# Scores of both attentions contracted over 32 rows, and the statistics of a context moved ahead of the scaling of the keys

## The chip, the cores and the metric

The kernel runs on one NeuronCore of one Trainium2 chip. The metric is the device time of one execution in microseconds (us). The kernel before takes 355.53 us, the median of three runs (354.77 to 355.6). Engines are named as the profile names them: PE (TensorE matmul), PEld (its weight load), DVE (VectorE), ACT (ScalarE), POOL (GpSimd), SP (the queue that issues the DMAs).

## The reference

Sixteen sequences of 64 latent rows and 256 context rows, both 256 wide, go through one cross-attention, one causal self-attention and a mixture of eight experts, with a residual around each.

```python
def xattn(Q, K, V, ...):           # Q = layernorm(x), K = V = context
    q = (layernorm(Q) * g + b) @ Wq      # 8 heads of 32 channels
    k = (layernorm(K) * g + b) @ Wk
    v = V @ Wv
    A = softmax(clip(q k^T / 16, -10000, 10000))
    O = layernorm(A v) * ln_g + ln_b
    return O + gelu(O @ Wo)
def attn(x):                       # 16 heads of 16 channels, causal
    q, k, v = split(x @ W_qkv + b_qkv)
    return softmax(mask(q k^T / 4)) v @ W_out + b_out
x = x + xattn(layernorm(x), ctx, ctx, ...)
x = x + attn(layernorm(x), ...)
x = x + ffn(layernorm(x), ...)     # 8 experts, each the 256 best tokens of 1024
```

## The kernel before

Two sequences form a pair: 128 latent rows fill the partitions. There are eight pairs, and each attention is a software pipeline of eight steps, one for each pair, written out by hand as one instruction list for each engine; every engine runs its own list in order and meets the others at semaphores. `schedule` writes steps 0 and 1, a loop for 2 to 5, and steps 6 and 7. Its flags tell what a step contains: `proj` (there is a next pair to project, steps 0 to 6), `ahead` (there is a pair after the next, steps 0 to 5), `post` (there is an earlier pair to finish, steps 1 to 7). After the two attentions come the search for the tokens of each expert and the experts themselves, which take the time from about 217 us on.

Step n of the cross-attention on TensorE (`xattn_step`, from L538): scores of pair n for channel group 0, transposes of the next queries, keys and values of pair n+1 (`keys_values`), scores for channel group 1, then the four transposes of the probabilities of pair n (`prob_transpose`) mixed with the two halves of `key_project` of pair n+1 and the transpose of the output of pair n-1, then `query_project` of pair n+1, `out_project` of pair n-1, and `values` of pair n. A channel group is 128 channels, or four heads. `scores` (L475) contracts over 64 rows, so over two heads at once; that the heads stay apart is the work of `bdq`, the queries in block-diagonal form, which `evac_q` (L938) writes with two instructions, each times a column of `head_scale`. Each matmul has 128 columns of weights (two heads times 64 queries) and 256 moving columns (the keys of one sequence), in float32; in the trace a float32 matmul is two records, so one call of `scores` is 8 records.

VectorE in a step (L993): `row_max` for the four quarters of the scores (a clip out of PSUM, L952, and a maximum, L954), `scale_k` twice (the keys of pair n+1 times the reciprocal deviation of their context row, L918), `evac_onT` (L958), `evac_q` of pair n+1 (L943), `query` of pair n+2 (L911), `ctx_stats` of pair n+2 (L901 to L906), then the normalisation of the output of pair n, which begins with the reciprocal of L1026 when `values` is done and ends at L1032; the next `row_max` follows it. The waits that matter: `query_project` and `out_project` need `evac_onT`, and the next `scores` need `evac_q` and the keys.

The reciprocal deviation of the context rows makes a round trip: `ctx_stats` gives the variance to POOL, which raises it to the power -1/2 (`key_rstd`, L1573, after `ctx_low`, L1577, in its list), SP writes it to DRAM (L316) and reads it back broadcast to all partitions (L321), and `scale_k` waits for the landing (`rstd_in`). `ctx_low` waits for `ctx_high` on ACT (L1352). In step 0 `ctx_high` of pair 2 stands at the end of ACT's list (L1397); from step 1 on `ctx_high` stands at the start. ACT's order towards the end of a step is exponentials of the last quarter (L1319), `evac_k` of half 0 (L1330, waits for the first `scale_k`), `evac_probT` of quarters 2 and 3 (L1341, which `values` needs), `evac_k` of half 1.

The self-attention step (L698, VectorE's from L1125) contracts over 64 rows too, which are four heads of 16 channels. The keys are written in block-diagonal form into `bdk`, half by VectorE (`block_keys`, L1065) and half by POOL (`block_keys_low`, L1689), each as two instructions of 256 columns times the mask `head_rows`, which POOL builds in its list of constants during step 0 (from L1638). The scores add to a causal mask that a matmul with `rep_id` puts into the bank first (L597). Then follow `attn_max` (L1056, L1057), and later in the step `attn_evac_v` (L1076) and `attn_residual` (L1094).

SP issues, after the round trip of pair 6 and before that of pair 7, the twelve DMAs of the self-attention's weights (L347 to L363).

PSUM is eight banks: scores in banks 0 and 1 (`S`), projections in 2 and 3 (`R`), transposed probabilities in 4 and 5 (`PT`), the output in 6, the rest in 7.

## Time and profile before

| what | value |
|---|---|
| median of 3 runs | 355.53 us (354.77 to 355.6) |
| the profiled execution, its own time | 354.45 us |
| its span, first to last instruction | 352.6 us |
| mean granted clock of TensorE | 0.989 of 2.4 GHz |
| PE busy | 314.4 us (89% of the span) |
| PEld busy | 264.8 us (75%) |
| DVE busy | 264.4 us (75%) |
| ACT busy | 223.4 us (63%) |
| POOL busy | 173.0 us (49%) |
| cross-attention, step 0 to step 7 | 18.7 to 135.9 us |
| self-attention, eight steps | 135.9 to about 208 us |

The shares are means over stages with different limits, so the prediction goes by single steps. In a row of the timeline the columns are: start (us from the start of the span), duration (us), engine, line, operation, tiles out<-in, shape out<-in, number of instructions, and in brackets the idle time of the engine before the first of them with what ended it. Ends of matmuls are modelled, so neighbouring matmul rows overlap by about 0.1 us.

### The profile page before, as it was taken

To read this page: it belongs to the slowest core of one execution; us is meant where nothing else is said; L and a number is where in the kernel's file an instruction comes from. 1 tells how busy PE (TensorE), PEld (TensorE's weight loads), DVE (VectorE), ACT (ScalarE), POOL (GpSimd) and SP (SyncE) were. 2 spreads that over 40 slices of the span, in tenths; PEclk is the share of its full clock that TensorE was granted. 3 is DMA by queue.
4 is the path that set the end of the run, shared out by engine and by line. 5 is a ranking of instruction groups with operands and counts; after the bars stand their busy time and mean duration, and the time that the engine had idled before them with its cause. 6 is when DMAs were issued, how large, how long until landed. Compare 5 with 4: busy or idle time off the path is not lost.

```text
span 352.6 us, 8709 instructions
## 1 busy us (share of the span) xinstructions
PE 314.4 (89%) x2990; PEld 264.8 (75%) x3001; DVE 264.4 (75%) x736; ACT 223.4 (63%) x447; POOL 173.0 (49%) x214
## 2 busy tenths in 40 slices
PE   8899899999999978889898967569998999999991
PEld 4588788888878856667677745128998999999991
DVE  3598877878768886789899875977688788766730
ACT  2467668576587667474544664402598988999770
POOL 2667856427254163334433324641456866685423
PEclk9999999999999999999999998999999999999997
DMA  6925425144162003920000011003628866966122
GB/s 206 366 59 148 64 92 149 7 146 96 53 156 37 22 0 127 337 76 17 31 30 15 31 46 45 1 2 85 216 39 275 233 194 211 302 167 176 17 30 30
DMA packets 28175, 38.22 MB, mean 108 GB/s; under 512 B 5168, under 2 KB 21680, under 8 KB 28144
## 3 DMA queue, kind: packets, MB, share of 16 engines
q1 hardware_dynamic: 25168, 33.88, 31.3%
q0 software_dynamic: 2976, 3.93, 6.1%
q8 instruction: 18, 0.29, 0.4%
q14 instruction: 13, 0.11, 0.1%
HBM read 33.60 MB, written 4.21 MB: 107 GB/s over the span
## 4 chain that ended last, share of the span: by engine, by line
PE 47%; DVE 16%; issue 13%; ACT 11%; DMA 5%; POOL 5%; POOLq 1%; SPq 0%; ACTq 0%; DVEq 0%
ACT hid_h L1542 4%; ACT bank L1543 4%; PE bank L845 3%; PE bank L482 3%; PE bank L493 3%; DMA shared<-rstd_dram 3%; PE bank L846 3%; PE bank L847 3%; PE bank L505 3%; DVE over L1160 3%; PE bank L459 2%; PE bank L830 2%; PE bank L832 2%; PE bank L831 2%; PE bank L418 2%
## 5 line engine op out<-in xcount | busy, mean ns | idle before, releaser
L1751 POOL DMA_INDIRECT out<-y,tok_out x16 | 29.8, 1863 | 34.0 <-ACT y L1513 31.8
L845 PE MATMUL bank<-w_h,hid_h 128*128 128x256 f32 x128 | 37.4, 292 | 2.2 <-DVE hid_l L1237 2.2
L1237 DVE TENSOR_TENSOR hid_l<-bank,hid_h 128x512 fp32r<-128x512 f32 x32 | 22.1, 692 | 21.8 <-ACT bank L1543 21.7
L1542 ACT ACTIVATE hid_h<-bank,b 128x256 fp32r<-128x256 f32 x64 | 33.0, 515 | 6.0 <-PE bank L832 5.7
L1319 ACT ACTIVATE arena<-arena,nmx 128x256 f32<-128x256 f32 x64 | 29.1, 502 | 11.8 <-DVE nmx L954 11.7
L830 PE MATMUL bank<-exT_h,w_h 128*128 128x256 f32 x128 | 36.3, 283 | 0.0
L846 PE MATMUL bank<-w_l,hid_h 128*128 128x256 f32 x128 | 35.7, 279 | 0.0
L847 PE MATMUL bank<-w_h,hid_l 128*128 128x256 f32 x128 | 35.6, 279 | 0.0
L831 PE MATMUL bank<-exT_l,w_h 128*128 128x256 f32 x128 | 35.6, 278 | 0.0
L832 PE MATMUL bank<-exT_h,w_l 128*128 128x256 f32 x128 | 35.6, 278 | 0.0
L1543 ACT ACTIVATE bank<-bank,b 128x256 f32<-128x256 f32 x64 | 31.6, 494 | 0.0
L1689 POOL TENSOR_TENSOR arena<-skT,head_rows 128x256 f32<-128x256 f32 x16 | 11.3, 729 | 32.7 <-ACT sqT L1417 32.7
L845 PEld LDWEIGHTS bank<-w_h,hid_h 128*128 128x128 f32 x128 | 24.0, 188 | 4.1 <-DVE hid_l L1237 3.9
L952 DVE TENSOR_SCALAR arena<-bank 128x512 f32<-128x512 f32 x32 | 21.9, 684 | 4.6 <-PE bank L482 4.2
L1573 POOL TENSOR_TENSOR c_rstd<-c_veps,minus_half 128x4 f32<-128x4 f32 x8 | 8.2, 1030 | 33.7 <-DVE c_veps L906 33.6
L1758 POOL TENSOR_TENSOR w_l<-shared,w_h 128x512 fp32r<-128x512 f32 x18 | 23.4, 1356 | 2.3 <-DVE thr L1186 1.6
L830 PEld LDWEIGHTS bank<-exT_h,w_h 128*128 128x128 f32 x128 | 24.2, 189 | 0.4 <-DVE exT_l L1295 0.4
L831 PEld LDWEIGHTS bank<-exT_l,w_h 128*128 128x128 f32 x128 | 24.1, 188 | 0.0
L846 PEld LDWEIGHTS bank<-w_l,hid_h 128*128 128x128 f32 x128 | 24.1, 188 | 0.0
L832 PEld LDWEIGHTS bank<-exT_h,w_l 128*128 128x128 f32 x128 | 24.0, 188 | 0.0
L847 PEld LDWEIGHTS bank<-w_h,hid_l 128*128 128x128 f32 x128 | 24.0, 188 | 0.0
L954 DVE TENSOR_REDUCE nmx<-arena 128x2 f32<-128x512 f32 x32 | 22.0, 686 | 1.1
(252 smaller groups left out, 969.7 us busy)
## 6 DMA issues: line engine op xcount, KB each, us to landing
shared<-in_w SPq DMA_DIRECT2D x16, 1024.0 KB, 9.0
shared<-in_ctxT SPq DMA_DIRECT2D x8, 512.0 KB, 7.1
shared<-in_ctx SPq DMA_DIRECT2D x8, 512.0 KB, 6.2
shared<-rstd_dram SPq DMA_DIRECT2D x7, 256.0 KB, 5.3
b<-in_b SPq DMA_DIRECT2D x8, 128.0 KB, 3.8
out<-x SPq DMA_DIRECT2D x8, 128.0 KB, 1.7
h_dram<-hh SPq DMA_DIRECT2D x8, 128.0 KB, 1.7
arena<-in_x SPq DMA_DIRECT2D x1, 640.0 KB, 8.8
```

The costliest lines, as they stand in the source:

```text
L830: mm(to, w1_h[u][:, c, cols], exT_h[:, c, :], start=(c == 0), stop=False)
L831: mm(to, w1_h[u][:, c, cols], exT_l[:, c, :], start=False, stop=False)
L832: last = mm(to, w1_l[u][:, c, cols], exT_h[:, c, :], start=False, stop=(c == DK - 1))
L845: mm(to, hid_h[:, f, cols], w2_h[u][:, f, :], start=(f == 0), stop=False)
L846: mm(to, hid_h[:, f, cols], w2_l[u][:, f, :], start=False, stop=False)
L847: last = mm(to, hid_l[:, f, cols], w2_h[u][:, f, :], start=False, stop=(f == FC - 1))
L1237: v.tensor_tensor(hid_l[:, fs, :], bank[k][:, :].rearrange("p (f n) -> p f n", f=2), hid_h[:, fs, :].bitcast(FP32), ALU.subtract).then_inc ...
L1319: last = a.activation(prob[:, h, :], prob[:, h, :], ACT.Exp, bias=nmx[:, h:h + 1])
L1542: a.activation(hid_h[:, f, :], features, ACT.Gelu, bias=bias)
L1543: last = a.activation(features, features, ACT.Gelu, bias=bias)
L1751: g.indirect_dma_start(out[:, :], bass.IndirectOffsetOnAxis(ap=tok_out[u][q][:, :], axis=0), y[u][q][:, :], None, compute_op=ALU.add).then ...
L1758: last = g.tensor_tensor(w1_l[u][:, :, cols], w1[u][:, :, cols], w1_h[u][:, :, cols].bitcast(FP32), ALU.subtract)
```

## The change

It has two parts.

The scores contract over 32 rows. In the cross-attention these are the channels of one head, so the queries need no block-diagonal form: `evac_q` is one instruction with a constant scale, and `head_scale` goes. One call of `scores` does both channel groups, 16 matmuls of 64 weight columns and 256 moving columns; the four row groups write four banks (`SX`: 4, 5, 0, 1), shared with `PT`, and the two sequences write the two halves of the partitions. The call stands at the start of the step; the second call, behind `keys_values`, goes. It waits for both halves of the keys (`k_set`, 2n+2) and for the evacuation of the last transposes (`pT_set`), and the head order in `prob` becomes 4g+i, which `values` follows. In the self-attention 32 rows are two heads: `bdk` and `head_rows` shrink to half their columns, and the scores are 16 matmuls of 128 moving columns where there were 8 of 256, with four mask matmuls of 256 columns for two of 512. The channels of the value and output weights are laid out in pieces of 32, which takes 18 DMAs on SP for 12, and POOL's constants take 28 instructions for 24.

The statistics of context n+2 (`ctx_stats`) move on VectorE from the end of the step to the place between the last `row_max` and the first `scale_k`.

```diff
-W_ALL, WK_ALL, SW_ALL = 16 * 3, 16 * 3, 16 * 12
+W_ALL, WK_ALL, SW_ALL = 16 * 3, 16 * 3, 16 * 18
 FIRST = 3
-ACONST, FCONST = 24, 1
+ACONST, FCONST = 28, 1
...
+        wide = [ctx.enter_context(nc.psum_tensor(f"banks{i}", [P, 2, 512], FP32)) for i in range(4)]
+        bank = [wide[i // 2][:, i % 2, :] for i in range(8)]
...
-            bdq = first("bdq", [P, 2, 2, P])
+            qx = first("qx", [P, 2, 2, P])[:, 0, :, :]
...
-        bdk = arena[:, 7, 0:1024].rearrange("p (g b h k) -> p g b h k", g=2, b=2, h=4)
+        bdk = arena[:, 7, 0:512].rearrange("p (g b h k) -> p g b h k", g=2, b=2, h=2)
...
+        SX = [bank[4], bank[5], bank[0], bank[1]]
+        SA = [wide[2], wide[0]]
...
-            for k in range(2):
-                for r in range(2):
-                    sp.dma_start(sw[:, 2, :, (2 * r + k) * 64:(2 * r + k + 1) * 64],
-                                 t["sw"][2].rearrange("(c p) n -> p c n", p=P)[:, :, (2 * k + r) * 64:(2 * k + r + 1) * 64]
+            for i in range(4):
+                for k in range(2):
+                    sp.dma_start(sw[:, 2, :, (2 * i + k) * 32:(2 * i + k + 1) * 32],
+                                 t["sw"][2].rearrange("(c p) n -> p c n", p=P)[:, :, (4 * k + i) * 32:(4 * k + i + 1) * 32]
                                  ).then_inc(sw_in, 16)
-            for k in range(2):
-                sp.dma_start(swo[64 * k:64 * k + 64, :, :],
-                             t["swo"][k * P:(k + 1) * P, :].rearrange("(r x) n -> x r n", r=2)).then_inc(sw_in, 16)
+            for r in range(2):
+                for k in range(2):
+                    sp.dma_start(swo[64 * r + 32 * k:64 * r + 32 * k + 32, :, :],
+                                 t["swo"][k * P:(k + 1) * P, :].rearrange("(c r x) n -> r x c n", c=2, r=2)[r]
+                                 ).then_inc(sw_in, 16)
...
-            def scores(n, g):
-                at_least(pe, max_step, 8 * n + 4 * g - 1)
-                for b in range(2):
-                    for r in range(2):
-                        rows = slice(64 * r, 64 * r + 64)
-                        last = mm(S[r][:, b * SK:(b + 1) * SK], bdq[rows, g, b, :], kT[rows, g, b * SK:(b + 1) * SK],
-                                  start=True, stop=True)
-                        if b == 1:
-                            last.then_inc(s_mm, 1)
+            def scores(n):
+                at_least(pe, pT_set, 4 * n)
+                if not isinstance(n, int):
+                    alone(pe)
+                for g in range(2):
+                    for b in range(2):
+                        for i in range(4):
+                            rows = slice(32 * i, 32 * i + 32)
+                            last = mm(SX[i][64 * b:64 * b + 64, g * SK:(g + 1) * SK], qx[rows, g, 64 * b:64 * b + 64],
+                                      kT[rows, g, b * SK:(b + 1) * SK], start=True, stop=True)
+                            if g == 1 and b == 1:
+                                last.then_inc(s_mm, 1)
...
-                for h in range(XH):
-                    if h % 2 == 0:
-                        pe.wait_ge(pT_set, 4 * n + h // 2 + 1)
-                    for k in range(2):
-                        for b in range(2):
-                            last = mm(O[64 * b:64 * b + 64, h, :],
-                                      probT[:, 2 * (h // 2) + b, k, 64 * (h % 2):64 * (h % 2) + 64],
-                                      v1[u][:, 2 * b + k, h, :], start=(k == 0), stop=(k == 1))
+                for i in range(4):
+                    pe.wait_ge(pT_set, 4 * n + i + 1)
+                    for g in range(2):
+                        for k in range(2):
+                            for b in range(2):
+                                last = mm(O[64 * b:64 * b + 64, 4 * g + i, :],
+                                          probT[:, 2 * i + g, k, 64 * b:64 * b + 64],
+                                          v1[u][:, 2 * b + k, 4 * g + i, :], start=(k == 0), stop=(k == 1))
                 last.then_inc(pv_mm, 1)
...
             def xattn_step(n, u, load, proj, post, ahead, second):
                 w = 1 - u
-                pe.wait_ge(k_set, 2 * n + 1)
+                pe.wait_ge(k_set, 2 * n + 2)
                 pe.wait_ge(q_set, n + 1)
-                scores(n, 0)
-                pe.wait_ge(k_set, 2 * n + 2)
+                scores(n)
...
                     qk_project(0)
-                scores(n, 1)
                 if not proj:
...
                 at_least(pe, amax_step, 4 * n)
                 pe.wait_ge(bdk_low_set, n + 1)
-                for r in range(2):
-                    mm(S[r][:, :], rep_id[:, :], causal[:, :, :], start=True, stop=False)
+                at_least(pe, apT_set, 2 * n)
+                for i in range(4):
+                    mm(SA[i // 2][:, i % 2, 0:4 * SQ], rep_id[:, :], causal[:, 0:4, :], start=True, stop=False)
                 for g in range(2):
                     for b in range(2):
-                        for r in range(2):
-                            rows = slice(64 * r, 64 * r + 64)
-                            last = mm(S[r][64 * b:64 * b + 64, 4 * SQ * g:4 * SQ * (g + 1)],
+                        for i in range(4):
+                            rows = slice(32 * i, 32 * i + 32)
+                            last = mm(SA[i // 2][64 * b:64 * b + 64, i % 2, 2 * SQ * g:2 * SQ * (g + 1)],
                                       sqT[rows, g, 64 * b:64 * b + 64], bdk[rows, g, b, :, :], start=False, stop=(g == 1))
-                            if g == 1 and b == 1:
+                            if g == 1 and b == 1 and i % 2 == 1:
...
             def evac_q(m):
                 dve.wait_ge(q_mm, m + 1)
-                for j in range(2):
-                    last = v.tensor_scalar(bdq[:, :, :, 64 * j:64 * j + 64],
-                                           X[:, 0:D].rearrange("p (g b n) -> p g b n", g=2, b=2),
-                                           head_scale[:, j:j + 1], None, ALU.mult)
-                last.then_inc(q_set, 1)
+                v.tensor_scalar(qx[:, :, :], X[:, 0:D].rearrange("p (g n) -> p g n", g=2), XSCALE, None,
+                                ALU.mult).then_inc(q_set, 1)
             def row_max(n, p):
                 dve.wait_ge(s_mm, 4 * n + p + 1)
                 h = slice(2 * p, 2 * p + 2)
-                link(v.tensor_scalar(prob[:, h, :], S[p % 2][:, :].rearrange("p (j k) -> p j k", j=2),
+                link(v.tensor_scalar(prob[:, h, :], SX[p][:, :].rearrange("p (j k) -> p j k", j=2),
                                      CLIP, -CLIP, ALU.min, ALU.max), max_step, 8 * n + 2 * p + 1)
...
                     query_stats(FIRST, PAIRS, 3)
                 row_max(n, 2)
                 row_max(n, 3)
+                if ahead:
+                    ctx_stats(n + 2, u, load + 1 - u)
                 if proj:
                     scale_k(n + 1, 1 - u, load, 0)
                     scale_k(n + 1, 1 - u, load, 1)
...
                     if ahead:
                         query(n + 2)
-                        ctx_stats(n + 2, u, load + 1 - u)
...
                 hs = slice(8 * g, 8 * g + 8)
-                grid = S[g][:, :].rearrange("p (h k) -> p h k", h=8)
-                link(v.reduce_max(amx[:, hs, :], grid, AX.X), amax_step, 4 * n + 2 * g + 1)
-                v.tensor_tensor(aprob[:, hs, :], grid, amx[:, hs, :].to_broadcast([P, 8, SQ]),
-                                ALU.subtract).then_inc(amax_step, 1)
+                grid = SA[g][:, :, 0:4 * SQ].rearrange("p r (h k) -> p r h k", h=4)
+                most = amx[:, hs, :].rearrange("p (r h) a -> p r h a", r=2)
+                link(v.reduce_max(most, grid, AX.X), amax_step, 4 * n + 2 * g + 1)
+                v.tensor_tensor(aprob[:, hs, :].rearrange("p (r h) k -> p r h k", r=2), grid,
+                                most.to_broadcast([P, 2, 4, SQ]), ALU.subtract).then_inc(amax_step, 1)
...
                     o = 2 * P + 64 * b
                     last = v.scalar_tensor_tensor(
-                        bdk[:, 0, b, :, :], R[1][:, o:o + 64].rearrange("p (a k) -> p a k", a=1).to_broadcast([P, 4, SQ]),
+                        bdk[:, 0, b, :, :], R[1][:, o:o + 64].rearrange("p (a k) -> p a k", a=1).to_broadcast([P, 2, SQ]),
                         bqk[:, 1, 0:1], head_rows[:, :, :], ALU.add, ALU.mult)
...
                 for u in range(2):
-                    g.memset(v1[u][:, :, :, XD:XD + 1], 1.0)
-                link(g.memset(head_scale[:, :], 0.0), const_set, 3)
-                for j in range(4):
-                    last = g.memset(head_scale[32 * j:32 * j + 32, j % 2:j % 2 + 1], XSCALE)
-                link(last, const_set, 4)
+                    last = g.memset(v1[u][:, :, :, XD:XD + 1], 1.0)
+                link(last, const_set, 3)
...
                 fill(head_rows[:, :, :], 1.0)
-                for r in range(2):
-                    pick(head_rows[64 * r:64 * r + 64, :, :], ALU.is_ge, 0, [[-16, 4], [0, SQ]], 1, 0.0)
-                    pick(head_rows[64 * r:64 * r + 64, :, :], ALU.is_ge, 15, [[16, 4], [0, SQ]], -1, 0.0)
+                for r in range(4):
+                    pick(head_rows[32 * r:32 * r + 32, :, :], ALU.is_ge, 0, [[-16, 2], [0, SQ]], 1, 0.0)
+                    pick(head_rows[32 * r:32 * r + 32, :, :], ALU.is_ge, 15, [[16, 2], [0, SQ]], -1, 0.0)
                 fill(causal[:, :, :], 0.0)
...
                     last = g.tensor_tensor(
                         bdk[:, 1, b, :, :],
-                        skT[:, 64 * b:64 * b + 64].rearrange("p (a k) -> p a k", a=1).to_broadcast([P, 4, SQ]),
+                        skT[:, 64 * b:64 * b + 64].rearrange("p (a k) -> p a k", a=1).to_broadcast([P, 2, SQ]),
                         head_rows[:, :, :], ALU.mult)
```

The two DMAs that lay out `bv` follow the same pattern as those of `sw`.

## Rows read from the trace of the kernel before

**Rows 1.** The page: the chain that ended last, shares of the span by engine.

```profile
PE 47%; DVE 16%; issue 13%; ACT 11%; DMA 5%; POOL 5%; POOLq 1%; SPq 0%; ACTq 0%; DVEq 0%
```

**Rows 2.** The timeline of TensorE, step 3 of the cross-attention.

```profile
64.69 0.49 PE L482 MATMUL bank<-shared,bdq 64*128 64x256 f32 x2
...
75.15 1.13 PE L459 MATMUL bank<-zqT,wq 128*128 128x128 f32 x8
...
77.08 2.06 PE L505 MATMUL bank<-v,arena 128*64 128x33 f32 x64
79.10 0.49 PE L482 MATMUL bank<-shared,bdq 64*128 64x256 f32 x2
```

**Rows 3.** The timeline of VectorE in the same step.

```profile
65.10 0.20 DVE L1026 RECIPROCAL rsum<-bank 128x8 f32<-128x8 f32 x1
...
66.72 0.68 DVE L952 TENSOR_SCALAR arena<-bank 128x512 f32<-128x512 f32 x1
...
70.16 0.69 DVE L952 TENSOR_SCALAR arena<-bank 128x512 f32<-128x512 f32 x1 [0.73 <-PE bank L482]
...
72.21 0.69 DVE L954 TENSOR_REDUCE nmx<-arena 128x2 f32<-128x512 f32 x1
73.39 1.29 DVE L918 TENSOR_TENSOR shared<-bank,shared 128x512 f32<-128x512 f32 x2 [0.49 <-DMA shared<-rstd_dram]
...
76.32 0.88 DVE L943 TENSOR_SCALAR bdq<-bank,head_scale 128x256 f32<-128x256 f32 x2 [1.31 <-PE bank L459]
...
77.44 1.40 DVE L901 BATCH_NORM_STATS2 c_stats<-shared 128x6 f32<-128x256 f32 x4
...
79.48 0.20 DVE L1026 RECIPROCAL rsum<-bank 128x8 f32<-128x8 f32 x1
```

**Rows 4.** The timeline of TensorE: first scores of steps 2, 6 and 7.

```profile
50.34 1.13 PE L482 MATMUL bank<-shared,bdq 64*128 64x256 f32 x8
...
108.45 1.13 PE L482 MATMUL bank<-shared,bdq 64*128 64x256 f32 x8
...
122.81 1.13 PE L482 MATMUL bank<-shared,bdq 64*128 64x256 f32 x8
```

**Rows 5.** Waits of the SP queue, 0 to 140 us (total us, times, longest).

```profile
SPq L60 <- POOL c_rstd L1573: 71.9, 7, 11.7
```

**Rows 6.** The timeline of VectorE, ACT and POOL, steps 0 and 1.

```profile
18.30 1.53 DVE L911 TENSOR_SCALAR zq<-arena,x_negmean,x_rr 128x256 f32<-128x256 f32 x1
...
28.84 0.69 DVE L954 TENSOR_REDUCE nmx<-arena 128x2 f32<-128x512 f32 x1
...
30.69 0.72 ACT L1330 ACTIVATE shared<-shared,kb 128x512 f32<-128x512 f32 x1 [0.21 <-DVE shared L918]
...
32.88 1.99 ACT L1352 CAST ctxT_h<-shared 128x1024 fp32r<-128x1024 f32 x2
...
34.01 2.35 POOL L1577 TENSOR_TENSOR ctxT_l<-shared,ctxT_h 128x1024 fp32r<-128x1024 f32 x1 [1.00 <-ACT ctxT_h L1352]
...
44.66 1.29 DVE L918 TENSOR_TENSOR shared<-bank,shared 128x512 f32<-128x512 f32 x2 [0.80 <-DMA shared<-rstd_dram]
```

**Rows 7.** The timeline of ACT, step 6 (first row) and step 7.

```profile
110.83 1.28 ACT L1319 ACT_TABLE_LOAD   x1
...
129.54 0.59 ACT L1341 COPY arena<-bank 128x512 f32<-128x512 f32 x1 [0.29 <-PE bank L493]
```

**Rows 8.** The timeline of TensorE and VectorE, self-attention, steps 1 and 5.

```profile
146.89 1.09 PE L603 MATMUL bank<-arena,sqT 64*64 64x256 f32 x16
148.03 0.69 DVE L1056 TENSOR_REDUCE amx<-bank 128x8 f32<-128x512 f32 x1 [2.07 <-PE bank L603]
...
190.38 0.87 DVE L1065 SCALAR_TENSOR_TENSOR arena<-bank,bqk,head_rows 128x256 f32<-128x256 f32 x2
...
191.15 1.03 PE L644 MATMUL bank<-swo,aoT 128*128 128x256 f32 x4
...
192.44 0.42 DVE L1094 TENSOR_TENSOR x<-bank,arena 128x256 f32<-128x256 f32 x1
```

More of the change, by code:

```diff
@@ L60, in alone @@
             engine.sem_inc(passed, 1)
-        bank = [ctx.enter_context(nc.psum_tensor(f"bank{i}", [P, 512], FP32)) for i in range(8)]
+        wide = [ctx.enter_context(nc.psum_tensor(f"banks{i}", [P, 2, 512], FP32)) for i in range(4)]
+        bank = [wide[i // 2][:, i % 2, :] for i in range(8)]
         preg, preb = sb("preg", [P, DK]), sb("preb", [P, DK])
@@ L127, in build @@
         nmx = sb("nmx", [P, XH])
-        head_scale = sb("head_scale", [P, 2])
         prob = arena[:, 5, :].rearrange("p (h k) -> p h k", h=XH)
@@ L143, in build @@
         bv, bo = sb("bv", [P, D]), sb("bo", [P, D])
-        head_rows = sb("head_rows", [P, 4, SQ])
+        head_rows = sb("head_rows", [P, 2, SQ])
         causal = sb("causal", [P, 8, SQ], BF16)
@@ L359, in _ @@
             for k in range(2):
-                sp.dma_start(bv[:, :].rearrange("p (r g x) -> p r g x", r=2, g=2)[:, :, k, :],
-                             t["bv"].rearrange("(a g r x) -> a g r x", a=1, g=2, r=2)[:, k].to_broadcast([P, 2, 64])).then_inc(sw_in, 16)
+                sp.dma_start(bv[:, :].rearrange("p (r g x) -> p r g x", r=4, g=2)[:, :, k, :],
+                             t["bv"].rearrange("(a g r x) -> a g r x", a=1, g=2, r=4)[:, k].to_broadcast([P, 4, 32])).then_inc(sw_in, 16)
             sp.dma_start(bo[:, :], t["bo"].rearrange("(a n) -> a n", a=1).to_broadcast([P, D])).then_inc(sw_in, 16)
@@ L518, in xattn_first @@
                 key_project(0, 0, 0)
-                pe.wait_ge(const_set, 2)
+                pe.wait_ge(const_set, 3)
                 zq_transpose(0)
@@ L987, in xattn_first @@
                 scale_k(0, 0, 1, 1)
-                dve.wait_ge(const_set, 4)
                 evac_q(0)
```

## The prediction

> **What bounds the kernel now.** I read the page first: its chain is TensorE for 47% of the span and VectorE for 16%, DMA, ACT and POOL share the rest [rows 1]. So TensorE leads, but never by far, and the change touches only the two attentions; from there I went by one step at a time in the timeline. In step 3 of the cross-attention the scores start at 64.69 and the next ones at 79.10, a pitch of 14.41 us [rows 2]. What is to be seen on VectorE [rows 3]: it starts the normalisation 0.41 us after the scores' start (65.10) because the statistics end just before it, waits 0.73 us for the second call of `scores`, 0.49 us for the reciprocal deviations from DRAM, 1.31 us for `query_project`. From `scale_k` (73.39) to the next scores (79.10) it is a fixed tail of 5.71 us: `scale_k`, `evac_onT`, then TensorE without a gap from 75.15 (`query_project`, `out_project`, `values`). TensorE ends its earlier work barely before that. Two loops of nearly one length, then, and a DMA wait between. Steps 2 to 5 together take 108.45 - 50.34 = 58.11 us, step 6 takes 14.36 [rows 4].
>
> **Scores over 32 rows.** One call of `scores` is 8 records in 1.13 us [rows 4], two row groups side by side: records of 256 columns that use the whole array are 0.22 us apart (four in 1.03 us, the last with its tail, L644 in [rows 8]), and 16 records of the self-attention, in two row groups and two column groups, take 1.09 us, so four of them run at once [rows 8]. The new call has 32 records on eight tiles, which the trace does not show. Bounds: eight at once, four rounds as in the 1.09 us row, 1.1 us; none at once, 32 x 0.22 = 7 us; four at once, 2.1 us. I take 1.1, since both rows run every tile that they have at once. TensorE is then rid of one call, 1.06 us a step (1.13 less the overlap of rows), and VectorE of its 0.73 us wait. The new wait for both halves of the keys costs nothing in steps 2 to 7, where `evac_k` is done before `values` is; `values` in its new order keeps its 64 records.
>
> The Trainium skill (TensorE: Matmul & The Clock Gate, the section "Wait — 56ns, not 53.3ns?") has a floor of about 62 ns for each matmul record in one decoding mode; by it 32 records take 2.0 us and not 1.1. The row of `values` speaks against it here, 64 records in 2.06 us, 32 ns each [rows 2].
>
> **The statistics moved.** They last from 77.44 to the next instruction at 79.48, 2.04 us [rows 3]. At the new place nothing covers them: VectorE has the last maximum just behind it and the fixed tail ahead. The new loop, from the scores' start: reciprocal at +0.10 instead of +0.41 (behind `values`, no longer behind the statistics); normalisation to the first clip 66.72 - 65.10 = 1.62; two quarters 2.65 and the last two 72.21 + 0.69 - 70.16 = 2.74, less the 0.09 by which rows overlap, so the last maximum ends at +7.0; statistics to +9.04; tail 5.71. Pitch 14.75 us. Four steps: 59.0 against 58.11, **+0.85 us**. The DMA wait does go: the variance leaves some 5 us earlier in a step and lands early in the next. But its 0.49 us, with the 0.73 and 0.31, is 1.5, and what comes is 2.04. TensorE then waits over 1 us before `query_project`, so its 1.06 us buys nothing here. In step 6, without statistics, the maxima could save all; but ACT loads a table until 112.11 [rows 7], its exponentials run on from there, and only the last transposes come earlier: I take **-0.65**, bounded by 0 and 1.06. In step 7 ACT waits for transposes that stand behind the second call [rows 7]: **-0.6**, same bounds.
>
> **Steps 0 and 1.** In step 0 the maxima end at 29.53 [rows 6], VectorE being late from the start; `evac_q`'s half (0.43 of 0.88 us, [rows 3]) does not help, as the next instruction is one that took 1.53 us for a work of 0.41, ending when POOL's did [rows 6]. The statistics of pair 2 now follow, so `scale_k` starts at 31.5. ACT's `evac_k`, until now at 30.69, starts at 32.2, and all behind it moves by 1.5: the transposes' copies, `evac_k` of half 1, and at the end of ACT's list `ctx_high` of pair 2 (32.88), which POOL had waited for 1.00 us [rows 6]. So `ctx_low` starts at 35.5, not 34.01, `key_rstd` follows it, then the DMA round trip, and `scale_k` of step 1, which waited 0.80 us for that DMA [rows 6], starts at 46.2 and not at 44.66. The tail is the same, so step 2 starts at 51.85: **+1.5 us**. VectorE itself gains 2 us in step 1, and that is no use. POOL's four more selects fit in the 1.00 us plus the 1.5 of that wait.
>
> **SP's queue.** Six more DMA issues stand ahead of the round trip of pair 7. SP spends 71.9 us in seven waits for `key_rstd`, 10 us each [rows 5], and the new statistics put some 5 us more between the landing and its use: even at 1 us an issue I count 0. Without that room they would cost what they last, once.
>
> **Self-attention.** VectorE is close to full in a step: `block_keys`, `attn_evac_v` and `attn_residual` follow one another from 190.38 to 192.44 [rows 8]. `block_keys` falls from 2 x 256 to 2 x 128 columns. The fixed part stays: 512 columns take 0.69 us (the maxima), 256 take 0.42 (`evac_onT`), [rows 3], so 128 fewer are worth 0.13 each, -0.27 a step. But `attn_residual` also needs `out_project`'s output, which ends at 192.18 for a start at 192.44 [rows 8]: of the 0.27 about 0.2 passes. POOL's half gets shorter too, beside other work. Scores: 32 records of 128 columns, in four rounds that are half as long, save 0.35 of 1.09 us; at the other end, with four tiles at once, nothing. That counts only where VectorE waits for them, as at 148.03 (2.07 us, [rows 8]), in steps 1 and 7. Sum: 0.32 in steps 1 and 7 for the scores, 0.2 in steps 1 to 5 for `block_keys`, nearly nothing in step 6: **-1.65**; bounds 0 and -3.
>
> **Sum.** +1.5 + 0.85 - 0.65 - 0.6 - 1.65 = -0.55 us. The profiled execution took 354.45 us itself, so 353.9; it lies 1.08 under the median of 355.53, against which the forecast is **355.0 us**, same within 0.3% (1.07 us, about what a measurement of this kernel can tell from no change). Own range 354.0 to 356.1.
>
> **Rivals.**
>
> A, slower: the row groups do not run eight tiles at once but four. Both calls in one then take 2.1 us. The first clip starts at +2.15, not +1.72: +0.4 in each of steps 2 to 5, 1.7 in all. Step 6 and 7 give nothing back (1.25), and the self-attention's scores save nothing (0.6). Together +3.5 on the forecast: 358.5. It decides from a call length of 1.7 us on, where the clip begins to wait. For it: no row with more than four tiles. Against: four tiles start within the same 1.09 us that two would need.
>
> The floor of the Trainium skill named above would give this same time by another way; the 12 below hold it too.
>
> B, slower: the self-attention gives nothing, because another chain there is as long (TensorE is dense from `qk_project` to `values`). Then 355.53 + 1.1 = 356.6.
>
> C, faster: the delay of steps 0 and 1 does not pass on, because the round trip is shorter when it starts later, or ACT gets to `ctx_high` by then all the same. Without +1.5: 353.5. Against: the 0.80 us wait [rows 6].
>
> D, faster, the plain count: TensorE is the bound and each step gives up a call and the DMA wait, 8 x 1.06 + 4 x 0.5 + 1.65 = 12 us: 343.4. Against: VectorE's loop of 14.75 us, which no gain on TensorE shortens.
>
> **Numbers.** Forecast 52%, A 12%, B 14%, C 17%, D 3%, other 2%. Faster by over 0.3% (under 354.46): a quarter of the forecast, C and D, 0.34. Slower (over 356.60): A, half of B, a little of the forecast, 0.22. Same: 0.44. Range 352.9 to 357.8: it takes in B and C, and cuts A's far end and D.
>
> **What would show it.** The call of `scores` as one row of 32 records, about 1.1 us; a row of 2 us is A. VectorE's `scale_k` without a DMA wait from step 2 on and at +9.0 from the scores' start; a pitch of 14.75; TensorE idle before `query_project`. In step 1 a `scale_k` at 46.2 that still waits for the DMA, and scores of step 2 at 51.85; a start at 50.3 or before is C. Self-attention steps 0.2 shorter; unchanged ones are B. A pitch under 14.3 us in steps 2 to 5 would make the whole reading wrong.

## The result, and the profile after it

The kernel after took 357.61 us (19 runs, 355.15 to 360.39), the kernel before 355.26 us beside it. The ratio is 1.006, 95% interval 1.0041 to 1.008: **slower by 0.6%**, where 355.0 us and no measurable change were forecast. The profiled execution of after took 355.7 us itself (span 354.0) against 354.45 (352.6), only 1.25 us more; the medians lie 2.35 us apart. So there are two things to explain: a loss on the chain, and a loss that most timed runs have and this profiled one has not. (Ratios leave out executions in a slower state, one of twelve in e1 and two of six in e5; medians take all.)

The page of the kernel after, chain by engine, against [rows 1]:

```profile
PE 29%; DVE 25%; issue 18%; ACT 13%; POOL 8%; DMA 3%; POOLq 1%; DVEq 0%; SPq 0%; ACTq 0%
```

VectorE has taken 9 points of the chain, TensorE has lost 18. TensorE of the kernel after in step 3 (timeline: start us, us, engine, line, operation; in brackets the idle time and who ended it), against [rows 2] and [rows 4]:

```profile
67.13 1.12 PE L492 MATMUL banks<-shared,qx 32*64 32x256 f32 x32
...
77.98 1.13 PE L467 MATMUL banks<-zqT,wq 128*128 128x128 f32 x8 [1.65 <-DVE onT L963]
78.94 1.03 PE L480 MATMUL banks<-wo,onT 128*128 128x256 f32 x4
79.90 2.06 PE L515 MATMUL banks<-v,arena 128*64 128x33 f32 x64
```

All 32 records of the new call take 1.12 us. `query_project` did not wait before the change; now it waits 1.65 us for VectorE's `evac_onT`. VectorE in the same step, against [rows 3]:

```profile
67.25 0.21 DVE L1031 RECIPROCAL rsum<-banks 128x8 f32<-128x8 f32 x1 [2.12 <-PE banks L515]
68.89 0.68 DVE L957 TENSOR_SCALAR arena<-banks 128x512 f32<-128x512 f32 x1
...
73.56 0.69 DVE L959 TENSOR_REDUCE nmx<-arena 128x2 f32<-128x512 f32 x1
74.16 1.40 DVE L910 BATCH_NORM_STATS2 c_stats<-shared 128x6 f32<-128x256 f32 x4
...
76.21 1.29 DVE L927 TENSOR_TENSOR shared<-banks,shared 128x512 f32<-128x512 f32 x2
77.42 0.42 DVE L963 COPY onT<-banks 128x256 f32<-128x256 f32 x1
79.14 0.42 DVE L950 TENSOR_SCALAR qx<-banks 128x256 f32<-128x256 f32 x1 [1.31 <-PE banks L467]
```

From the last maximum to `scale_k` nothing waits: the statistics stand there, 2.05 us (74.16 to 76.21), with TensorE idle at the other end. The DMA wait is gone, but VectorE now idles 2.12 us for `values` and 1.31 us before `qx`. Either is a place for some or all of the statistics; the experiments below show what each costs. Steps 0 and 1, against [rows 6]:

```profile
31.78 1.29 DVE L927 TENSOR_TENSOR shared<-banks,shared 128x512 f32<-128x512 f32 x2
32.50 0.72 ACT L1336 ACTIVATE shared<-shared,kb 128x512 f32<-128x512 f32 x1 [1.75 <-DVE shared L927]
...
35.82 2.35 POOL L1583 TENSOR_TENSOR ctxT_l<-shared,ctxT_h 128x1024 fp32r<-128x1024 f32 x1 [1.61 <-ACT ctxT_h L1358]
38.12 1.04 POOL L1579 TENSOR_TENSOR c_rstd<-c_veps,minus_half 128x4 f32<-128x4 f32 x1
...
46.47 1.29 DVE L927 TENSOR_TENSOR shared<-banks,shared 128x512 f32<-128x512 f32 x2 [2.39 <-DMA shared<-rstd_dram]
```

This is the chain of the prediction: `scale_k`, ACT, `ctx_low`, `key_rstd`, and `scale_k` of step 1 waiting for its DMA. Against [rows 6], `ctx_low` was late by 1.81 us and `scale_k` of step 1 by 1.81; 0.27 of it is there from the start, as step 0 began that much later (18.96 for 18.69).

The span, cut at the starts of the scores, adds up in every kernel ("best" is the last kernel of the experiments; us; each is one profiled execution):

| stretch | before | after | 32 rows only | move only | statistics in the wait | best |
|---|---|---|---|---|---|---|
| to step 0 | 18.69 | 18.96 | 18.91 | 18.88 | 19.07 | 18.63 |
| steps 0 and 1 | 31.65 | 33.19 | 32.28 | 37.02 | 32.25 | 30.66 |
| steps 2 to 5 | 58.11 | 59.78 | 56.16 | 63.69 | 53.42 | 53.44 |
| step 6 | 14.36 | 13.69 | 13.69 | 14.35 | 13.69 | 13.69 |
| step 7 | 13.12 | 12.50 | 12.49 | 13.13 | 14.07 | 12.48 |
| self-attention, 0 to 6 | 67.04 | 66.12 | 66.11 | 66.88 | 66.13 | 66.12 |
| rest | 149.63 | 149.76 | 149.46 | 149.95 | 149.67 | 149.28 |
| span | 352.60 | 354.00 | 349.10 | 363.90 | 348.30 | 344.30 |

### The profile page after: what moved, and what is told of

The parts are those of the page before. It is cut to its first block, busy times and chain, and to the rows that moved or that the text cites. A ratio compares the mean times of both kernels' runs of the same rounds, so it can differ in the third digit from the quotient of the medians.

```text
span 354.0 us, 9248 instructions
## 1 busy us (share of the span) xinstructions
PE 304.5 (86%) x3273; PEld 259.6 (73%) x3273; DVE 257.5 (73%) x728; ACT 221.8 (63%) x447; POOL 168.9 (48%) x213
## 4 chain that ended last, share of the span: by engine, by line
PE 29%; DVE 25%; issue 18%; ACT 13%; POOL 8%; DMA 3%; POOLq 1%; DVEq 0%; SPq 0%; ACTq 0%
ACT banks L1549 4%; ACT hid_h L1548 4%; DVE arena L957 3%; PE banks L515 3%; PE banks L854 3%; DVE over L1166 3%; PE banks L856 3%; PE banks L855 3%; DVE c_stats L910 2%; DVE shared L927 2%; PE banks L480 2%; PE banks L839 2%; PE banks L467 2%; DMA shared<-rstd_dram 2%; DVE hid_l L1243 2%
## 5 line engine op out<-in xcount | busy, mean ns | idle before, releaser
L854 PE MATMUL banks<-w_h,hid_h 128*128 128x256 f32 x128 | 37.4, 292 | 2.2 <-DVE hid_l L1243 2.1
L1548 ACT ACTIVATE hid_h<-banks,b 128x256 fp32r<-128x256 f32 x64 | 33.0, 516 | 6.2 <-PE banks L841 6.0
L839 PE MATMUL banks<-exT_h,w_h 128*128 128x256 f32 x128 | 36.3, 284 | 0.0
L841 PE MATMUL banks<-exT_h,w_l 128*128 128x256 f32 x128 | 35.7, 279 | 0.0
L840 PE MATMUL banks<-exT_l,w_h 128*128 128x256 f32 x128 | 35.6, 278 | 0.0
L856 PE MATMUL banks<-w_h,hid_l 128*128 128x256 f32 x128 | 35.6, 278 | 0.0
L855 PE MATMUL banks<-w_l,hid_h 128*128 128x256 f32 x128 | 35.6, 278 | 0.0
L1549 ACT ACTIVATE banks<-banks,b 128x256 f32<-128x256 f32 x64 | 31.6, 494 | 0.0
L839 PEld LDWEIGHTS banks<-exT_h,w_h 128*128 128x128 f32 x128 | 24.2, 189 | 0.4 <-DVE exT_l L1301 0.4
L840 PEld LDWEIGHTS banks<-exT_l,w_h 128*128 128x128 f32 x128 | 24.1, 188 | 0.0
```

The source lines that it names most:

```text
L839: mm(to, w1_h[u][:, c, cols], exT_h[:, c, :], start=(c == 0), stop=False)
L840: mm(to, w1_h[u][:, c, cols], exT_l[:, c, :], start=False, stop=False)
L841: last = mm(to, w1_l[u][:, c, cols], exT_h[:, c, :], start=False, stop=(c == DK - 1))
L854: mm(to, hid_h[:, f, cols], w2_h[u][:, f, :], start=(f == 0), stop=False)
L855: mm(to, hid_h[:, f, cols], w2_l[u][:, f, :], start=False, stop=False)
L856: last = mm(to, hid_l[:, f, cols], w2_h[u][:, f, :], start=False, stop=(f == FC - 1))
```

## Experiments: which part costs

**Only the 32-row scores (e1).** The statistics go back to the end of the step:

```diff
                 row_max(n, 3)
-                if ahead:
-                    ctx_stats(n + 2, u, load + 1 - u)
...
                         query(n + 2)
+                        ctx_stats(n + 2, u, load + 1 - u)
```

> Only the 32-row scores: the statistics of context n+2 stand at the end of step n again, as in the kernel before. Theory (the chain that sets steps 1 to 5 runs through VectorE's statistics, and they were moved onto it): scale_k of step 1 is back near 43 to 44 us, scores of step 2 start at about 50.3 instead of 52.15, and four pitches of steps 2 to 5 sum to about 58.1 again (the DMA wait of scale_k returns), with the gains of steps 6 and 7 (-1.3) and of the self-attention (-0.9) kept: about 353 us, some 2 us below the kernel before, about 4 us below the kernel after. Rival 1 (the 32-row scores themselves cost: every head pair now waits for the whole call, and the first maximum starts later): pitches stay near 14.9 and the time stays at 357 to 358. Rival 2 (nothing of the move, only TensorE's clock differs): 357.6 and a granted clock near 0.98.

Measured: 353.0 us, ratio 0.9901 (0.9867 to 0.9934). Steps 2 to 5 took 56.16 us, 2 better than expected, though `scale_k` waits for its DMA again, and longer than in [rows 3]:

```profile
71.45 0.69 DVE L959 TENSOR_REDUCE nmx<-arena 128x2 f32<-128x512 f32 x1
73.53 1.29 DVE L927 TENSOR_TENSOR shared<-banks,shared 128x512 f32<-128x512 f32 x2 [1.40 <-DMA shared<-rstd_dram]
```

So the kernel with the 32-row half of the change alone gains 1%, and the move turned that into a loss. Measured against this kernel, the move cost 0.91 us in steps 0 and 1 and 3.62 in steps 2 to 5.

**Only the move (e2)**, in the kernel before:

```diff
                 row_max(n, 3)
+                if ahead:
+                    ctx_stats(n + 2, u, load + 1 - u)
...
                         query(n + 2)
-                        ctx_stats(n + 2, u, load + 1 - u)
```

> Only the statistics of context n+2 moved behind the last maximum, scores by 64 rows as in the kernel before. Theory (the move costs 2.04 us a step on the chain VectorE - TensorE, and gives back the DMA wait of 1.5): scores of step 2 start at about 51.8 to 52.1 (+1.5 to +1.8), pitches of steps 2 to 5 near 14.9 to 15.2 with the idle time of TensorE before query_project, steps 6, 7 and self-attention as before: 358.5 to 359.5 us, ratio 1.010 to 1.013. Rival 1 (it is the 32-row scores that cost): 355 to 356, as before. Rival 2 (the clock): the time follows the granted clock of each run; 359 only where it is near 0.98.

Measured: 365.81 us, ratio 1.0251 (1.0197 to 1.0305). The sign was right and the size far off. The two parts don't add: with 64 rows the second call of scores stands 4.30 us behind the first, the third clip waits for it, and the statistics come behind that.

```profile
77.32 0.69 DVE L952 TENSOR_SCALAR arena<-bank 128x512 f32<-128x512 f32 x1 [0.99 <-PE bank L482]
...
79.37 0.69 DVE L954 TENSOR_REDUCE nmx<-arena 128x2 f32<-128x512 f32 x1
79.97 1.39 DVE L901 BATCH_NORM_STATS2 c_stats<-shared 128x6 f32<-128x256 f32 x4
...
82.02 1.29 DVE L918 TENSOR_TENSOR shared<-bank,shared 128x512 f32<-128x512 f32 x2
```

The scores of this step started at 71.86, so `scale_k` is at +10.16 and not +9.08, and four pitches make 63.69 us. (Its step 1, 21.16 us, also holds a stretch of low clock from 50.9 us on.)

**The statistics in a wait (e3).** The kernel after, `ctx_stats` one place later:

```diff
                 row_max(n, 3)
-                if ahead:
-                    ctx_stats(n + 2, u, load + 1 - u)
                 if proj:
                     scale_k(n + 1, 1 - u, load, 0)
                     scale_k(n + 1, 1 - u, load, 1)
                 if post:
                     evac_onT(n - 1)
+                if ahead:
+                    ctx_stats(n + 2, u, load + 1 - u)
```

> The kernel after with the statistics of context n+2 one place later: behind evac_onT(n-1), where VectorE waits for TensorE's query_project anyway (in step 0 behind scale_k). Theory (the statistics cost what they push scale_k late, and are free in VectorE's wait for query_project): no DMA wait of scale_k from step 2 on, scale_k 2.04 us earlier than in the kernel after, TensorE no longer idle 1.76 us before query_project, pitches of steps 2 to 5 near 13.2 to 13.9 us instead of 14.95, scores of step 2 at 50.3 to 50.8: 348 to 352 us. Rival 1 (the transfer chain statistics - POOL - rstd - DMA is too long for that place and scale_k waits for its DMA again by the same 1.5 us): pitch 14.5 to 14.9, 354 to 356. Rival 2 (32-row scores cost): 356 to 358.

Measured: 350.16 us, ratio 0.9834 (0.9783 to 0.9884). VectorE, then TensorE, in step 3:

```profile
71.65 0.68 DVE L927 TENSOR_TENSOR shared<-banks,shared 128x512 f32<-128x512 f32 x1
...
73.39 0.41 DVE L963 COPY onT<-banks 128x256 f32<-128x256 f32 x1
73.72 1.40 DVE L910 BATCH_NORM_STATS2 c_stats<-shared 128x6 f32<-128x256 f32 x4
...
75.76 0.42 DVE L950 TENSOR_SCALAR qx<-banks 128x256 f32<-128x256 f32 x1
...
72.80 1.04 PE L503 MATMUL banks<-ident,arena 128*128 128x128 f32 x8
73.95 1.13 PE L467 MATMUL banks<-zqT,wq 128*128 128x128 f32 x8
```

`query_project` no longer waits, `scale_k` has no DMA wait, the same 2.0 us of VectorE lie in the time in which it waited for TensorE, and the mean pitch is 13.36 us. The cost of the move was its place, not its work: 1.6 us a step lie between a start at +7.0 us from the scores' start (kernel after) and one at +9.1 here. And +9.1 is still early enough for the DMA, where +12.1 (e1) is not.

**The first step (e5, from e3).** GpSimd computes `key_rstd` of pair 2 ahead of `ctx_low`, in step 0 alone:

```diff
                 if ahead:
+                    if not post:
+                        key_rstd(n + 2, u)
                     ctx_low(n + 2, u)
-                    key_rstd(n + 2, u)
+                    if post:
+                        key_rstd(n + 2, u)
```

> The kernel with the statistics in VectorE's wait (e3_stats_in_wait), and in step 0 alone GpSimd computes key_rstd of pair 2 ahead of ctx_low instead of behind it. Theory (steps 1 and 2 are set by ctx_low 2.35 us - key_rstd 1.03 us - round trip through DRAM - scale_k of step 1): key_rstd ends at about 35.3 instead of 38.02, scale_k of step 1 no longer waits for its DMA and starts at 43.9 to 44.3 instead of 45.64 (after the last maximum); TensorE's keys_values start about 0.6 us later at 37.7; scores of step 2 at 49.9 to 50.5 instead of 51.32, all behind unchanged: 348.8 to 349.6 against 350.16. Rival (TensorE's own list in step 1, with its start behind ctx_low, is as long as that chain): scores of step 2 at 51.3 to 51.9 and 350 to 350.7.

Measured: 348.97 us, ratio 0.9766 (0.9705 to 0.9828), which overlaps the 0.9834 (0.9783 to 0.9884) of e3. Its profile has the clock low from 38.0 us, in the very step in question, and the scores of step 2 at 51.33, so it decides nothing. The profile of the last kernel below does.

**The self-attention alone (e8).** All edits of the change to the self-attention (32-row scores, `block_keys`, DMAs, masks) in the kernel before, nothing else:

```diff
-                for r in range(2):
-                    mm(S[r][:, :], rep_id[:, :], causal[:, :, :], start=True, stop=False)
+                at_least(pe, apT_set, 2 * n)
+                for i in range(4):
+                    mm(SA[i // 2][:, i % 2, 0:4 * SQ], rep_id[:, :], causal[:, 0:4, :], start=True, stop=False)
...
```

> The kernel before with the self-attention part of the change alone (scores of 32 rows there, block_keys over 2 x 128 columns, six more DMA issues); cross-attention and the statistics as before. Theory (from the traces of before and after: steps 0 to 6 of the self-attention took 67.04 and 66.11 us): the cross-attention's times stay, the self-attention's steps 0 to 6 take 66.1 us, and the whole 354.6 to 355.1 against 355.87 of before in the last call, ratio 0.997 to 0.998. Prediction on record for this part: -1.65 us, ratio 0.9955. Rival (the self-attention's gain in the kernel after came from something else in it, such as the order of the PSUM banks at the join): steps 0 to 6 stay at 67.0 us, ratio 1.000.

Measured: 354.36 us, ratio 0.9953 (0.9925 to 0.9981); the interval holds both the 1.65 us of the prediction and the 0.9 of the traces, so it shows a gain and does not fix its size. One row was not expected:

```profile
118.20 1.29 DVE L922 TENSOR_TENSOR shared<-banks,shared 128x512 f32<-128x512 f32 x2 [1.21 <-DMA shared<-rstd_dram]
```

In step 6 `scale_k` waits 1.21 us for its DMA, where it waited for none in before, and the step takes 15.09 us and not 14.36. It looks like the case of the prediction's remark on SP's queue, six more issues in front of that round trip without the earlier statistics. The queue itself says otherwise. The write and the read of the round trip, before and then e8:

```profile
110.24 0.34 SPq L316 DMA_DIRECT2D rstd_dram<-c_rstd  x1
113.16 0.32 SPq L321 DMA_DIRECT2D shared<-rstd_dram  x1
```

```profile
110.58 0.34 SPq L318 DMA_DIRECT2D rstd_dram<-c_rstd  x1
115.03 0.33 SPq L323 DMA_DIRECT2D shared<-rstd_dram  x1
```

The write is issued 1.79 us after the start of the scores in both, and SP had even waited 1.4 us for POOL in e8, so the issues held nothing up. What is longer is the wait for the write to land, 4.0 us for 2.4, and the read follows it. The 32-rows-only kernel (e1) has the same eighteen issues and waited 2.6 us there. Why the write was slow in this one execution stays open.

The profile does not give the size of the self-attention's gain cleanly either: steps 0 to 6 took 67.94 us, because the clock fell there too (0.63 from 158 to 162 us) and step 2 took 11.30 us. The other six steps took 56.64 us, against 57.12 in before and 56.45 in after.

## Experiments: TensorE's clock

In the 19 runs of after, the time goes with the mean granted clock: 355.15 to 355.70 us at 0.988 to 0.992, 356.76 to 360.39 at 0.965 to 0.985. First I suspected the new wait before `query_project` and put work into it (e4, from the kernel after):

```diff
                 prob_transpose(n, 3)
+                if ahead and post:
+                    for _ in range(6):
+                        mm(bank[0][:, :], idle_rows[:, 0:P], idle_rows[:, :], start=True, stop=True)
                 if proj:
```

> The kernel after with six 128x512 bf16 matmuls without use put into TensorE's idle time before query_project (steps 1 to 5); they work while it waited, and nothing else is changed. Theory of the clock (the profiled execution of the kernel after took 355.7 us at a granted clock of 0.992, but most of its timed runs 357 to 359 us at 0.97 to 0.98; the idle time before query_project lets the clock fall): granted clock 0.988 and more in most runs, median 355.5 to 356.3 us. Rival (the clock falls in another stage, or for another reason): clocks spread over 0.965 to 0.99 as before, median 357.3 to 358. Rival 2 (the fill lengthens the chain): pitches longer than 14.95 in the profile and a time above 358 at any clock.

Measured: 358.02 us, ratio 1.0058 (1.0026 to 1.0091), with clocks (0.965 to 0.987) no higher than those of after. So that wait is not where most of the loss comes from. But its profile caught a fall. Windows of that kernel (bounds, length, busy us and records of each engine, then the granted clock):

```profile
131.00:135.00 4.00, 1.83 (x14) 1.12 (x12) 3.89 (x11) 4.00 (x12) 1.67 (x4) 1.00 0.00 0
135.00:139.00 4.00, 4.00 (x44) 3.23 (x46) 0.68 (x2) 2.76 (x5) 0.00 (x0) 0.59 0.00 0
139.00:143.00 4.00, 4.00 (x72) 3.07 (x70) 1.89 (x10) 1.55 (x5) 0.41 (x1) 0.50 0.27 31
```

It falls to 1.2 GHz at the end of step 7, behind four microseconds in which TensorE was busy for 1.83, and stays there until about 149 us. Step 7 took 14.74 us and not 12.50, step 0 of the self-attention 12.75 and not 10.66: 4.3 us in this execution, which took 360.50 us, as much as the slowest of the 19 runs of after (360.39). There it waits for ACT before its last transposes, 1.17 and 0.62 us in the kernel after; before the change the first of the two was 0.82. So the gaps were filled:

```diff
+                if not proj:
+                    for _ in range(5):
+                        mm(bank[6][:, :], idle_rows[:, 0:P], idle_rows[:, :], start=True, stop=True)
                 prob_transpose(n, 2)
+                if not proj:
+                    for _ in range(3):
+                        mm(bank[6][:, :], idle_rows[:, 0:P], idle_rows[:, :], start=True, stop=True)
                 prob_transpose(n, 3)
```

This was done in e3 (e6) and in the kernel after (e7):

> e3_stats_in_wait with eight 128x512 bf16 matmuls without use in TensorE's two idle gaps of step 7 (1.17 and 0.62 us, before the transposes of the last two head quarters), ahead of the self-attention. Theory of the clock (the profiles that caught an extra stretch at 1.2 GHz near here have it start right behind those gaps: at 127.65 in e3, at 135.71 in e4, 13.65 us long): granted clock 0.986 and above in most runs, stretches there gone, median 349.3 to 349.9 against 350.16, spread of the runs under 2.5 us instead of 4.2. Rival (the clock falls for another reason): clocks down to 0.97 as before, the same time within 0.3 us. Rival 2 (the fill lengthens the step): scores of the self-attention more than 0.3 us later, 350.5 and more.

> The kernel after with the same eight matmuls in the two gaps of step 7, and nothing else. Theory of the clock: 13 of 19 runs of the kernel after had a granted clock of 0.985 or less and took 356.8 to 360.4 us, the others 355.2 to 355.7; with the gaps filled most runs are at 0.985 to 0.992 and the median is 355.5 to 356.3 us. Rival (another cause): median 357.3 to 358, clocks down to 0.965. Rival 2 (the fill lengthens the step): above 358 at any clock.

Measured: 348.38 us, ratio 0.9789 (0.9745 to 0.9832), against 0.9834 without, intervals that overlap; and, for the kernel after, 355.61 us, ratio 0.9997 (0.9967 to 1.0026), against 1.006 without. In the first, step 7 took 12.47 us where its unfilled partner's profile had 14.07 with the clock at 0.58 from 127 to 131 us. (The expectation of e7 counts 13 of the 19 runs of after at 0.985 or less; it is 15.) To be sure that this was not the chip, after (e11), after with the fill (e12) and before with the fill (e9) ran on one chip:

> The kernel after once more, on one chip with e9 and e12, so that the effect of the eight matmuls is read within one call: ratio to before 1.004 to 1.008 as in its first 19 runs. If it is at 1.000 to 1.002 here, the measured slow-down belonged to the chip it was measured on.

> The kernel after with the eight matmuls in step 7, as in e7, now beside the kernel after. Theory (a stretch of 1.2 GHz at the join costs 1.6 us and falls in most runs of the kernel after): 1.5 to 2.2 us under e11. Rival (e7's 0.9997 was the chip): less than 0.7 us under e11.

> The kernel before with the same eight matmuls in its two gaps of step 7 (0.82 and 0.62 us there). The question: is the loss at the join the kernel's own, or does the change bring it, by its longer first gap (1.17 us)? Theory A (the change brings it): before gains nothing, ratio 0.998 to 1.001 and the same spread. Theory B (both lose there, as often): ratio near 0.994, about -2 us, as the kernel after gained by the same edit (1.006 to 0.9997).

Measured: after 357.52 us, 1.0069 (1.0042 to 1.0096); after with the fill 355.46, 1.0027 (0.9995 to 1.0058); before with the fill 355.67, 1.0022 (0.9993 to 1.0051). By the medians the fill takes 2.06 us off the kernel after, by the ratios 1.5 (1.0069 and 1.0027, whose intervals overlap a little; those of e7 and of the first 19 runs do not). It takes nothing off the kernel before. Where the clock does not fall, the fill changes nothing: step 7 takes 12.50 us in the profiles of e7 and e12 as in the first of after. So its gain is in the executions where the clock would have fallen. The mean granted clock shows this poorly: it rose only from 0.982 to 0.984 in the median run (e7) and from 0.984 to 0.988 (e12), since the clock falls at other places too, where it costs little. This second profile of after (e11) has two losses in it. Its windows, then the same ones of the first profile of after:

```profile
46.00:49.00 3.00, 1.68 (x11) 1.47 (x10) 1.62 (x3) 1.99 (x4) 3.00 (x3) 0.79 0.57 223
49.00:52.00 3.00, 3.00 (x28) 2.42 (x27) 0.74 (x2) 0.68 (x2) 0.41 (x1) 0.64 0.05 6
...
135.00:138.00 3.00, 2.38 (x12) 1.65 (x10) 1.65 (x6) 2.02 (x5) 0.00 (x0) 0.75 0.02 5
138.00:141.00 3.00, 3.00 (x65) 2.64 (x64) 0.00 (x0) 2.52 (x5) 0.00 (x0) 0.68 0.00 0
```

```profile
46.00:49.00 3.00, 1.87 (x17) 1.66 (x16) 1.62 (x3) 1.80 (x4) 3.00 (x3) 1.00 0.63 247
49.00:52.00 3.00, 3.00 (x72) 2.62 (x70) 0.75 (x2) 1.92 (x3) 0.78 (x1) 1.00 0.09 9
...
135.00:138.00 3.00, 3.00 (x72) 2.62 (x69) 0.39 (x1) 2.42 (x5) 0.00 (x0) 1.00 0.03 5
138.00:141.00 3.00, 2.54 (x53) 1.85 (x50) 2.44 (x19) 2.79 (x7) 0.77 (x2) 1.00 0.53 128
```

What a low clock does there, on TensorE of the second profile: `query_project` of step 1, which takes 1.13 us at full clock, and `values` of step 7, which takes 2.06:

```profile
48.05 2.05 PE L467 MATMUL banks<-zqT,wq 128*128 128x128 f32 x8 [1.32 <-DVE onT L963]
...
138.34 2.75 PE L515 MATMUL banks<-v,arena 128*64 128x33 f32 x64
```

Step 1 was 19.00 us long and not 17.29, step 7 14.08 and not 12.50: +1.71 and +1.58. The start of step 0 was 0.40 earlier by chance and everything else differed by -0.09 in sum; 2.80 in the span.

**The best of them (e10).** Statistics in the wait, `key_rstd` first in step 0, fill in step 7:

> e3_stats_in_wait with key_rstd of pair 2 ahead of ctx_low in step 0 and with the eight matmuls in step 7. If the two gains are of different places they add: scores of step 2 at 49.7 to 50.3 in a run with no stretch of 1.2 GHz there (51.11 in e6), step 7 at 12.47 us, median 346.8 to 347.8 against 348.38 of e6 and 348.97 of e5. Rival (TensorE's list of step 1 is as long as the chain): scores of step 2 at 51.1 to 51.4 and 348.0 to 348.8.

Measured: 347.51 us, ratio 0.9804 (0.977 to 0.9838). It is the shortest median, but before was shorter beside it too (355.05 us); the ratios of e5 and e6 (0.9766, 0.9789) are not to be told from it. The profile is what decides. `scale_k` of step 1, and TensorE's scores of step 2:

```profile
42.37 0.69 DVE L933 TENSOR_TENSOR shared<-banks,shared 128x512 f32<-128x512 f32 x1 [1.31 <-PE banks L457]
...
49.29 1.08 PE L492 MATMUL banks<-shared,qx 32*64 32x256 f32 x26
```

It no longer waits for a DMA but for TensorE, and step 1 took 15.33 us, where it took 16.92 in e3 and 16.86 in e6, which have no low clock there. So step 1 did hang on that round trip, as the prediction had it.

## Why the prediction was wrong, by its own steps

The forecast was 355.0 us, slightly faster, and the kernel took 357.61, slower. No single step did this. The sum of the terms gave -0.55 us where the span grew by 1.40: two terms were mis-sized, steps 2 to 5 by 0.82 and the self-attention by 0.73, and 0.27 and 0.13 came at the start and in the rest. A further 0.83 us is the step from the profiled execution to the median.

- **One call of 32 records in 1.1 us: right** (1.12). Rival A (2.1 us) is out, and so is the time by the 62 ns that the Trainium skill (TensorE: Matmul & The Clock Gate, section "Wait — 56ns, not 53.3ns?") gives as a floor for each record in one decoding mode: 32 in 1.12 us are 35 ns each here.
- **Steps 0 and 1, +1.5: right in number, in part by luck** (+1.54, scores of step 2 at 52.15 for 51.85). The chain is the one named. But all of it was put down to the move, and the run with 32 rows only already has 0.63 of it in its profile. Rival C is out.
- **Steps 6 and 7, -0.65 and -0.6: right** (-0.67, -0.62).
- **Steps 2 to 5, +0.85: mis-sized** (+1.67). (Four pitches of 14.75 us are 59.0, so the sum itself gives +0.89.) The mechanism was as put, mean pitch 14.95 and not 14.75. Of step 3's 0.17 more, `scale_k` is 0.04 late (+9.08 for +9.04) and the tail is 5.84 for 5.71, as the next scores start 2.15 us behind the start of `values` and not 2.02. I took the tail as fixed although its last piece ran into a call of another form; that this form is the reason is not shown.
- **Self-attention, -1.65: mis-sized** (-0.92). The scores got 0.40 us shorter (0.69 for 1.09) and step 1 as well (8.10 to 7.70), which leaves nothing for `block_keys` there; it was counted at 0.2 in each of steps 1 to 5 and steps 2 to 5 gave 0.53 together. VectorE in step 4 of the kernel after shows where the rest went:

```profile
182.41 0.60 DVE L1071 SCALAR_TENSOR_TENSOR arena<-banks,bqk,head_rows 128x128 f32<-128x128 f32 x2
...
184.36 0.42 DVE L1100 TENSOR_TENSOR x<-banks,arena 128x256 f32<-128x256 f32 x1 [0.23 <-PE banks L653]
```

`block_keys` did get its 0.27 us shorter (0.60 for 0.87), but `attn_residual`, which followed without a wait in before, now waits for `out_project`, 0.22 to 0.33 us in each of steps 2 to 5. The prediction named that limit and let 0.2 of the 0.27 pass. Rival B stood between: half of the term is there. In step 7 VectorE's wait for the scores fell from 0.51 to 0.17 us, but the rest of the span is no shorter; the clock falls there in both executions, at different work.

- **From the profiled execution to the median: a step without a ground.** I added 1.08 us, the distance of before's own time to its median, and took that as fixed. It is one execution's luck: after's median lies 1.91 above its first profile's 355.7 and 0.98 below its second's 358.5 (e11). The prediction did not speak of the clock. An idle gap on TensorE ahead of dense work has a price of its own when the clock falls behind it, here 1.58, 1.71 and 4.3 us.

The profiles' terms put the kernel 1.25 us above before; what is left of the 2.35 us, about 1.1, I put down to the clock. With the fill the kernel is not to be told from before. That the fill works through the clock is shown only by profiles: with 32-row scores in the cross-attention, three of the six profiles without this fill show the fall at the join and none of the four with it; with 64 rows none of four does.

What stays open: how often each loss falls, and why one execution has it and the next has not. Of 14 profiles, three show a fall at the join (e3, e4, e11), two around `query_project` of step 1 (e2, e11), three at about 38 us in step 1 (e5, e7, e12) and one in the self-attention (e8); all but e5 also have one between 202 and 220 us. No profile has one before `query_project` in steps 2 to 5, which also stays unexplained.

The prediction also missed the comparison that mattered. It priced the two parts of the change as one loop, and so called "no change" what is a gain of 1% (0.9901) and a loss of 1.6% (1.006 / 0.9901, each against before beside it).

## What to carry to other kernels

When work is taken off the path by moving it, look for the engine's own waits first: here 2 us of VectorE cost 1.6 us a step more right behind the last maximum than a few instructions later, inside its wait for TensorE. The wait has to be early enough for what hangs on the result: at the end of the step `scale_k` waited 1.40 us for the DMA. Price each part of a change alone as well as both together; one may hide the other's loss. And when a change opens an idle gap on TensorE ahead of dense work, reckon with the clock: look at the granted clock of several runs, and fill the gap if it costs nothing.

## What the runs showed of the hardware, beyond what was expected

- Eight tiles of 32 x 64 run side by side: 32 records of 256 columns on them take 1.12 us, where 8 records on two row groups took 1.13 [rows 4].
- The granted clock fell to 1.2 GHz behind gaps on TensorE of 1.18 and 0.62 us (step 7) and of 1.32 us (step 1), with TensorE busy for 1.83 of the 4 us before it in one case. The first profile of the same kernel had 1.17 and 0.62 us, and 1.13 us in step 1, at full clock.
- A fall cost 1.58 and 1.71 us (e11) and, where it lasted until about 149 us, 4.3 us (e4), with TensorE's next work on the chain. At 0.66 over 37 to 42 us (e12) and 38 to 43 us (e7), behind a gap of 1.88 us, step 1 took 17.60 and 17.45 us against 17.29: at most 0.3 us, as TensorE waits later in that step anyway.
